# The looped rounds of a graph network's node stage, written out eight to a pass of the loop

### Which function is being tuned?

```python
def _fctp_scalar_attr(xs, xv, Ws, Wv, a):            # layers 0 to 2, on every node
    out_s = xs @ Ws * (a / np.sqrt(xs.shape[1]))[:, None]
    out_v = jnp.einsum('nuc,uw->nwc', xv, Wv) * (a / np.sqrt(xv.shape[1]))[:, None, None]
    return (out_s, out_v)

# layer 3, on every node
x = node_input + _merge(ps, pv)
s2, v2 = _eq_ln(x, ln2_w0, ln2_b0, ln2_w1)
fs, fv = _eq_lin(s2, v2, f1_ws, f1_bs, f1_wv)        # each times node_attr
sc = jax.nn.silu(fs[:, :M0])
fv = fv * jax.nn.sigmoid(fs[:, M0:])[:, :, None]
os_, ov = _eq_lin(sc, fv, f2_ws, f2_bs, f2_wv)       # each times node_attr
return x + _merge(os_, ov)

# around each layer l
x = _layernorm(x + layer_l(x, ...), axis=-1)
```

### What was edited?

`run_rounds` gets a parameter `together`. The loop's body holds `together` rounds, one after the other, and the loop runs `(rounds - 1) // together` times; the round's number in each copy is the loop's register times `together` and a constant. The five engines of the node stage pass 8, so that the 48 looped rounds are 6 passes of a body eight times as long; the other stages keep 1. The order of the steps, what each does and what each waits for are the same.

```diff
+NODE_TOGETHER = 8
...
-def run_rounds(eng, rounds, order, part, steps, lanes=LANES):
+def run_rounds(eng, rounds, order, part, steps, lanes=LANES, together=1):
...
-    with eng.Fori(1, rounds) as i:
-        for step, n, behind in mine:
-            steps[step](n, i - behind)
+    with eng.Fori(0, (rounds - 1) // together) as k:
+        for more in range(together):
+            for step, n, behind in mine:
+                steps[step](n, k * together + (1 + more - behind))
...
-            run_rounds(sp, rounds, order, part, dict(load=load_x, ...), lanes)
+            run_rounds(sp, rounds, order, part, dict(load=load_x, ...), lanes, NODE_TOGETHER)
```

More of the change, by code:

```diff
@@ L594, in store_table @@
                 return store
-            run_rounds(sp, rounds, order, part, dict(load=load_x, store1=store_table(1), store2=store_table(2)), lanes)
+            run_rounds(sp, rounds, order, part, dict(load=load_x, store1=store_table(1), store2=store_table(2)), lanes, NODE_TOGETHER)
             for n in range(lanes):
@@ L645, in _ @@
                 roots=lambda n, i: ffn_roots(p, ffn, t, i + 1, n),
-                out_roots=lambda n, i: ffn_out_roots(p, ffn, t, i + 1, n)), lanes)
+                out_roots=lambda n, i: ffn_out_roots(p, ffn, t, i + 1, n)), lanes, NODE_TOGETHER)
         @block.vector
@@ L724, in _ @@
                 out_merge=lambda n, i: out_merge(v, ffn, t, i + 1, n),
-                out_widen=lambda n, i: out_widen(v, ffn, t, i + 1, n), offset_out=offset_out), lanes)
+                out_widen=lambda n, i: out_widen(v, ffn, t, i + 1, n), offset_out=offset_out), lanes, NODE_TOGETHER)
         @block.scalar
@@ L780, in _ @@
                 ffn_copy=lambda n, i: ffn_copy_turned(act, ffn, t, i + 1, n),
-                activate=lambda n, i: ffn_activate(act, ffn, t, i + 1, n)), lanes)
+                activate=lambda n, i: ffn_activate(act, ffn, t, i + 1, n)), lanes, NODE_TOGETHER)
         @block.tensor
@@ L844, in _ @@
                 turn1=turn(1), turn2=turn(2), mult0=multiply(0), mult1=multiply(1), mult2=multiply(2),
-                ffn_turn=turn_normed, hidden=hidden, ffn_out=out_rows), lanes)
+                ffn_turn=turn_normed, hidden=hidden, ffn_out=out_rows), lanes, NODE_TOGETHER)
 def edge_weights(nc, sem, sb, inp, w, l):
```

### What did one profiled run look like?

The page is one execution under the profiler, slowest core; times in us unless marked ns, Lnnn a source line. Parts: engine busy times, 40 slices in busy tenths (PEclk is TensorE's granted clock), DMA queues, the critical chain, the costliest instruction groups (busy, mean ns, idle before and its releaser), DMA issues. The chain is left out here.

```text
span 9844.5 us, 239871 instructions
## 1 busy us (share of the span) xinstructions
PE 8404.7 (85%) x58323; PEld 7674.5 (78%) x58323; DVE 8019.7 (81%) x40247; ACT 4426.4 (45%) x16907; POOL 5264.7 (53%) x6608
## 2 busy tenths in 40 slices
PE   7999999999998899978887788867887888669998
PEld 7999999999998788866666677756777777558887
DVE  6888888888888788868888688867888888767776
ACT  5888788887887333323222233322222222212222
POOL 4666666666665777755555455544444444324443
PEclk9999999999999999989999899987888888779999
DMA  2444344443443333322222222221111111111111
GB/s 93 129 128 128 125 127 127 127 127 125 130 127 111 72 77 78 77 62 67 68 68 68 54 57 57 57 45 36 39 40 40 40 40 39 36 40 54 54 54 46
DMA packets 1015604, 754.54 MB, mean 77 GB/s; under 512 B 459288, under 2 KB 975596, under 8 KB 1015166
## 3 DMA queue, kind: packets, MB, share of 16 engines
q1 hardware_dynamic: 737918, 458.36, 17.5%
q0 software_dynamic: 164352, 162.20, 6.8%
q10 hardware_dynamic: 112896, 130.11, 3.7%
HBM read 362.07 MB, written 393.72 MB: 77 GB/s over the span
## 5 line engine op out<-in xcount | busy, mean ns | idle before, releaser
L129 PE MATMUL bank<-ident 128*128 128x128 f32 x10000 | 1480.2, 297 | 97.1 <-PEq L893 58.7
L129 PEld LDWEIGHTS bank<-ident 128*128 128x128 f32 x10000 | 1417.4, 213 | 145.6 <-issue 59.3
L746 ACT ACTIVATE nodes_x<-nodes_z 128x161 f32<-128x161 f32 x2352 | 983.8, 422 | 355.9 <-DVE nodes_z L670 353.0
L1213 POOL DMA_INDIRECT table<-edge_new,edge_into_now x600 | 733.3, 1222 | 563.8 <-issue 512.7
L824 PE MATMUL bank<-self_v,nodes_v_t 128*128 128x98 f32 x4704 | 1024.4, 301 | 0.0
L822 PE MATMUL bank<-self_s,nodes_s_t 128*128 128x65 f32 x4704 | 872.6, 269 | 135.6 <-DVE ffn_y L237 132.0
L822 PEld LDWEIGHTS bank<-self_s,nodes_s_t 128*128 128x128 f32 x4704 | 779.8, 202 | 180.8 <-issue 156.4
L670 DVE SCALAR_TENSOR_TENSOR nodes_z<-bank,nodes_z 128x162 f32<-128x162 f32 x2352 | 796.0, 380 | 120.3 <-PE bank L824 105.9
L1181 POOL DMA_INDIRECT edge_rows<-table,edge_ends_now x416 | 521.1, 1253 | 598.2 <-DVE edge_carry L1066 532.3
L824 PEld LDWEIGHTS bank<-self_v,nodes_v_t 128*128 128x128 f32 x4704 | 758.6, 203 | 0.0
L1447 ACT ACTIVATE edge_sums<-bank 125x163 f32<-125x163 f32 x600 | 151.2, 304 | 1283.3 <-PE bank L1535 1283.3
(11 more groups left out here) (496 smaller groups left out, 29411.0 us busy)
## 6 DMA issues: line engine op xcount, KB each, us to landing
table<-nodes_z SPq DMA_DIRECT2D x784, 164.0 KB, 1.8
nodes_z<-rows SPq DMA_DIRECT2D x392, 164.0 KB, 2.6
table<-nodes_z ACTq DMA_DIRECT2D x392, 164.0 KB, 2.8
out<-nodes_res ACTq DMA_DIRECT2D x392, 160.0 KB, 1.8
nodes_v_t<-x_t SPq DMA_DIRECT2D x392, 96.0 KB, 2.1
edge_dst_row<-dst SPq DMA_DIRECT2D x300, 122.1 KB
ordered<-edge_new SPq DMA_DIRECT2D x200, 160.2 KB
edge_rows<-ordered SPq DMA_DIRECT2D x200, 160.2 KB
```

Of the source, the lines that this page charges most:

```text
L129: pe.matmul(banks[2 * ((n + lead) % LANES) + odd][:, 0:128], w["ident"][:, :], w["ident"][:, :], start=True, stop=True)
L746: ins = act.activation(x3[:, k, :], z[:, l + 1, k, 0:X], ACT.Square, bias=z[:, l + 1, k, MEAN:MEAN + 1], scale=-1.0, accum_out=total[:, l, ...
L1213: p.indirect_dma_start(target, bass.IndirectOffsetOnAxis(ap=e["into_now"][:, k:k + 1], axis=0), e["new"][:, n, j, :], None, bounds_check=n ...
```

### How fast was the old version?

| | before |
|---|---|
| time, median of 3 runs | 9825.08 us (9823.76 to 9835.9) |
| time of the profiled execution | 9846.19 us |
| span of its profile | 9844.5 us |
| TensorE (PE) busy, whole span | 8404.7 us (85%) |
| VectorE (DVE) busy, whole span | 8019.7 us (81%) |
| ScalarE (ACT) / GpSimd (POOL) busy | 4426.4 us (45%) / 5264.7 us (53%) |
| mean granted TensorE clock, whole span | 0.933 of full speed |

### What was expected?

TensorE was taken to set the node stage's pace, broken once a round at VectorE's jump. Removing 42 jumps at 5.5 us gives 231 us, 225 us after small waits: 9600 us predicted, range 9560 to 9690 us.

### What happened to the run time?

The kernel now needs 2.3% less time.

With eight rounds to a pass the kernel took 9607.53 us (median of 4 runs, 9598.94 to 9620.01), against 9830.49 us of the kernel before on the same chip: a ratio of 0.9774, 95% interval 0.9757 to 0.9791, 223 us less. The profiled execution took 9598.94 us, with a span of 9597.2 us and a mean granted clock of 0.948 of full speed (before 0.933).

A forecast was written before the change was run, and what follows sets the result against it.

The forecast's parts named there:

- TensorE sets the pace between jumps: Node stage, between two jumps of the loop: TensorE busy for all 44.00 us at full clock, VectorE for 42.24.
- a round without a jump takes 57.7 us: Node stage: three lanes pass in 21.63 us between jumps, so a round takes 57.7 us against 63.2 us with its jump.
- A jump was priced at 5.5 us: Node stage, each jump back: 2.8 us of TensorE waiting plus 2.5 us lost at half clock, agreeing with 5.5 us a round.
- the clock falls because of the gap: TensorE after VectorE's gap: granted 0.50 for some 5.1 us while it has work, losing about 2.5 us.
- 6 us were to be given back: Node stage: VectorE's work nearly fills the round, so small waits take a little of the 231 us, leaving 225 us.
- the 225 us: Whole kernel: expected net gain after small waits of VectorE, all on the path that sets the end.
- 231 us: Node stage: gain from 42 of 48 jumps taken away at 5.5 us each, before small waits.
- The feared other side: VectorE's longer loop body: fetched afresh, running dry three times a round, 6.8 us more in 48 rounds, near 10150 us; slower 0.05.

### Why was the prediction right?

The main cause: at each jump back of its loop VectorE stood still for 3.4 us, waiting for instruction code. With VectorE's loop alone written out the kernel took 9594.55 us, with all loops but VectorE's 9831.69 us, against 9832.52 us before. That it is the code that was waited for, and not the branch, is read from two things: an instruction packet starts inside each of VectorE's 31 gaps in 2000 us, and with every jump kept and only the hint added the gap fell to 0.6 us, the 157 instruction packets fell to none, and the time to 9605.72 us. TensorE, which sets the pace, lost about half of each gap's 5.3 us while it stood idle behind VectorE (2.8 us) and half at a lower clock afterwards (some 2.5 us).

Point by point:

- TensorE sets the pace between jumps, and a round without a jump takes 57.7 us, it was said from three lanes in 21.63 us. After the change three lanes take 21.68 us, 57.8 us a round, and TensorE is busy for 452.94 of 453 us between two jumps. Right.
- A jump was priced at 5.5 us: the difference of the rounds, or 2.8 us that TensorE idles and 2.5 us that it loses at half clock behind the gap. The change gave 223 us for 42 jumps, 5.3 us each. The two parts read the same from 2000 us of the kernel before: 87.3 us idle and a mean clock of 0.96, 2.8 us and some 2.5 us for each of 31.6 rounds.
- That the clock falls because of the gap was only read from one stretch of the trace (0.50 for 5.1 us at full work). It was shown by an operation of 3.48 us on VectorE in place of the removed jumps: the kernel took 9822.99 us, 5.1 us more for each operation, at a granted clock of 0.96 in the node stage as before, where it was 1.00 without them. That the one stretch lay near the mean was luck: in the 8 us behind each of the 31 gaps of the kernel before the granted clock was 0.50 to 0.79 behind 26 and 1.00 behind the other five. How much a gap of that size costs with the clock held up was not tried.
- 6 us were to be given back in small waits of VectorE, since its work nearly fills the round. The measured 223 us lie near the 225 us, but that reason isn't what the trace shows: between the jumps TensorE doesn't wait. Nor are the jumps that are left dearer on the whole: TensorE idles 3.8 us at each in place of 2.8, but a mean clock of 1.00 over the 2000 us leaves under 2 us a jump for what it loses behind them. In the two profiled executions the node stage became 235 us shorter (3184 to 2949 us), so nothing was given back there. That the forecast came within some 2 us of the measured gain is luck: the interval of the ratio, 0.9757 to 0.9791, is 205 to 239 us, and 225 and 231 us can't be told apart in it.
- The feared other side was that code that had run from what the engine held must now be fetched all along, and runs dry, at 10150 us. More is fetched, but VectorE doesn't run dry: in the kernel after, two instruction queues bring 434 packets (4.79 MB) in 2000 us against 157, and no gap over 2 us shows on VectorE other than at the five jumps. With the four other loops written out and VectorE's kept, 451 packets came in and the time stayed the same (ratio 1.0, 0.9991 to 1.001). Its premise, code that runs from what is held, fits the kernel with the hint (no packet in 2000 us) and not the kernel before, which already fetched 5 packets a round; and with VectorE's loop alone written out fewer came, 109 in 2000 us. The packets of the kernel after (queue, packets, MB, share of 16 engines):

```profile
q8 instruction: 150, 2.46, 0.5%
q14 instruction: 284, 2.33, 0.4%
```

What the diff did beyond that was not needed: writing out four of the five loops neither helped nor hurt beyond the interval.

### What carries over to other kernels?

An idle time that ends on "issue", once a pass, at the same step, was here a jump with an instruction packet inside the gap (3.4 us, and 0.6 us where no packet came): where you see one, look for instruction packets in the DMA view, and find the one engine on whose gap the others wait. `hint_back_edge` on the loops took it away as fully as writing out eight rounds did (9605.72 and 9607.53 us), and with less code. Price a short gap ahead of a busy TensorE with the clock that it loses behind it: here an idle time of 2.8 us cost 5.3 us in the mean.

### What was not expected of the hardware?

- Code had been fetched again in every round (157 packets, 1.29 MB in 31.6 rounds), though it need not have been: with the hint no instruction packet came in 2000 us. With VectorE's loop alone written out, 109 came. What an engine holds from one round to the next no run shows.
- In the longer body TensorE too stands still at its own jump, 3.8 us in the mean, and GpSimd and ScalarE show "issue" gaps there as well (3.59 us and 2.10 us at the first jump); with one round to a pass TensorE's 87.3 us of idle time were its 31 waits for VectorE.
- The clock didn't fall at every gap. In the kernel before it stayed at 1.00 behind five of 31 gaps of nearly one size (2.7 to 2.9 us). At one of them TensorE's first matmul, the wait before it, and the 8 us from there (busy times in the order of the windows above, then the clock) read:

```profile
934.27 0.41 PE L822 MATMUL bank<-self_s,nodes_s_t 128*128 128x65 f32 x2 [2.79 <-DVE ffn_y L237]
```

```profile
934.27:942.27 8.00, 8.00 (x61) 7.52 (x61) 7.59 (x42) 6.73 (x27) 4.92 (x9) 1.00 0.25 87
```

In the kernel after, TensorE had idled 3.56 us at the first of the five jumps that are left and was granted 1.00 behind it; behind the last the mean over 6.2 us was 0.72. So the 5.3 us of a jump are a mean over falls and none. What decides between them no run shows.
